# Cross-attention with layer norm: moving K and V placements in the SyncE issue order

**Trace summary.** The page is one execution under the profiler, slowest core; times in us unless marked ns, Lnnn a source line. Parts: engine busy times, 40 slices in busy tenths (PEclk is TensorE's granted clock), DMA queues, the critical chain, the costliest instruction groups (busy, mean ns, idle before and its releaser), DMA issues.

```text
span 616.4 us, 12772 instructions
## 1 busy us (share of the span) xinstructions
PE 592.8 (96%) x3856; PEld 471.9 (77%) x3856; DVE 520.2 (84%) x1060; ACT 507.7 (82%) x1558; POOL 492.1 (80%) x640
## 2 busy tenths in 40 slices
PE   8999988999999999999999999999999999997995
PEld 7878677787868878787878878787887878785763
DVE  5677767888979988888988888888998888898888
ACT  6788858898988889898988989898888988786851
POOL 4577457797987979797997979799797979687784
PEclk9999998999999999999999999999999999999999
DMA  8822444354554645555354555445453543542103
GB/s 279 225 72 51 126 144 129 89 151 119 156 157 113 175 121 162 150 154 157 94 158 117 146 142 153 121 140 158 141 155 90 156 125 117 175 120 78 52 36 120
DMA packets 60756, 82.02 MB, mean 133 GB/s; under 512 B 22544, under 2 KB 23056, under 8 KB 60688
## 3 DMA queue, kind: packets, MB, share of 16 engines
q1 hardware_dynamic: 60688, 81.21, 45.2%
HBM read 39.53 MB, written 16.78 MB: 91 GB/s over the span
## 4 chain that ended last, share of the span: by engine, by line
PE 72%; DVE 9%; POOL 5%; ACT 4%; SPq 4%; DMA 3%; issue 3%; POOLq 0%; DVEq 0%; ACTq 0%
PE bank L439 24%; PE bank L538 22%; PE bank L477 9%; PE bank L488 7%; PE bank L511 4%; PE bank L492 2%; ACT pr L645 2%; PE bank L516 2%; DMA xraw<-xT 2%; DVE al L820 2%; SPq L312 2%; DVE pr L798 1%; ACT ah L616 1%; DMA qs<-qs 1%; DVE nm L804 1%
## 5 line engine op out<-in xcount | busy, mean ns | idle before, releaser
L645 ACT ACTIVATE pr<-pr,nm 128x77 f32<-128x77 f32 x1024 | 270.1, 348 | 40.1 <-DVE nm L804 36.6
L989 POOL TENSOR_TENSOR pn<-pr,rec 128x512 f32<-128x512 f32 x128 | 134.8, 1053 | 74.5 <-DVE rec L813 66.9
L798 DVE SCALAR_TENSOR_TENSOR pr<-msk,bank 128x308 f32<-128x308 uint8 x256 | 109.4, 468 | 30.4 <-PE bank L477 25.0
L811 DVE TENSOR_REDUCE sm<-pr 128x8 f32<-128x616 f32 x128 | 100.6, 786 | 13.9 <-ACT pr L645 13.5
L477 PE MATMUL bank<-ks,qs 128*128 128x234 f32 (+1 forms) x672 | 103.8, 290 | 4.6 <-DVE pr L798 3.6
L804 DVE TENSOR_REDUCE nm<-pr 128x8 f32<-128x616 f32 x128 | 101.8, 795 | 4.4
L439 PE MATMUL bank<-xh,wqh 128*128 128x512 f32 x256 | 101.8, 398 | 1.4 <-POOL xl L974 1.4
L538 PE MATMUL bank<-woh,ah 128*128 128x512 f32 x256 | 101.3, 396 | 1.5 <-DVE al L820 1.4
L616 ACT ACTIVATE ptr<-bank 128x512 f32<-128x512 f32 (+1 forms) x256 | 95.4, 426 | 8.5 <-PE bank L488 8.4
L538 PE MATMUL bank<-woh,al 128*128 128x512 f32 x256 | 100.8, 394 | 0.0
L538 PE MATMUL bank<-wol,ah 128*128 128x512 f32 x256 | 100.8, 394 | 0.0
(11 more groups left out here) (86 smaller groups left out, 918.5 us busy)
## 6 DMA issues: line engine op xcount, KB each, us to landing
qs<-qs SPq DMA_DIRECT2D x336, 64.0 KB, 2.3
xraw<-xT SPq DMA_DIRECT2D x58, 256.0 KB, 3.8
xres<-x SPq DMA_DIRECT2D x58, 256.0 KB, 2.7
out<-y SPq DMA_DIRECT2D x56, 256.0 KB, 2.3
ptr<-xT SPq DMA_DIRECT2D x6, 256.0 KB, 9.5
zt<-x SPq DMA_DIRECT2D x6, 256.0 KB, 4.2
out<-zt SPq DMA_DIRECT2D x6, 256.0 KB, 2.0
ks<-khc SPq DMA_DIRECT2D x36, 38.5 KB, 2.5
```

What stands on the lines that cost most here:

```text
L645: last = nc.scalar.activation(s, s, ACT.Exp, bias=nm[:, t % 2, h:h + 1], scale=1.0)
L798: nc.vector.scalar_tensor_tensor(out=pr[:, 4 * g:4 * g + 4, :], in0=msk[:, m % MR, t % 4, :].unsqueeze(1).broadcast_to([P, 4, LK]), scalar ...
L811: nc.vector.tensor_reduce(sm[:, t % 2, hs], pr[:, hs, :], AX.X, ALU.add).then_inc(v_sum, 1)
L989: nc.gpsimd.tensor_tensor(pn[:, half, 0:4, :].rearrange("p s (e k) -> p (s e) k", e=2), pr[:, hs, 0:KM], rec[:, t % 2, hs].unsqueeze(2).br ...
```

**Old kernel.**

| what | value |
|---|---|
| time, median of 3 | 618.18 us (617.78 to 618.19) |
| the profiled execution's own time / its span | 618.18 us / 616.4 us |
| TensorE (PE) busy over the span | 592.8 us (96%) |
| TensorE busy, 62 to 77 / 77 to 92 / 92 to 108 us | 14.16 / 13.62 / 13.54 us |
| TensorE busy, 108 to 123 / 185 to 308 us | 14.93 / 122.76 us |
| granted TensorE clock, 77 to 92 / 92 to 108 / 108 to 123 us | 1.00 / 0.89 / 1.00 |
| SyncE's first issue of tile 4 (a slice of x) | 62.94 us |
| SyncE's issues for tile 6 | 75.60 to 85.5 us |
| first matmul of the scores of tile 8 in the chain (L477) | 95.20 us |

**Computes.**

```python
# x: [4, 2048, 512], ctx: [4, 77, 512], 16 heads of 32, all float32
q = (x @ wq);  k = (ctx @ wk);  v = (ctx @ wv)          # split in heads
scores = einsum('bhqd,bhkd->bhqk', q, k) / sqrt(32)
scores = where(mask, -inf, scores)
attn = softmax(scores) @ v                              # [4, 2048, 512]
out = attn @ wo + x
return (out - mean) / sqrt(var + 1e-5) * gamma + beta
```

**Patch.** The 12 copies of `place_k(0, ...)` leave the place ahead of tile 0 and are issued at the end of SyncE's tile 4. The two calls of `place_v` for batch 3 move from tiles 14 and 18 to tiles 5 and 6. The loads of gamma and beta move from tile 6 to tile 5. The third V part goes to `vs[:, 2]`, which shares its place with `y[:, 2]`, so `vl` is gone and ScalarE waits for the batch 3 copies before it writes `y[:, 2]`.

```diff
-KS_AT = {10: (1, 0, KN // 2), 12: (1, KN // 2, KN)}
+KS_AT = {4: (0, 0, KN), 10: (1, 0, KN // 2), 12: (1, KN // 2, KN)}
...
-PLACE = {2: ((1, 0), (1, 1)), 3: ((2, 0), (2, 1)), 14: ((3, 0),), 18: ((3, 1),)}
+PLACE = {2: ((1, 0), (1, 1)), 3: ((2, 0), (2, 1)), 5: ((3, 0),), 6: ((3, 1),)}
...
-            vs = early("vs", [P, 2, 4, 2, 2, HD])
+            vs = early("vs", [P, 3, 4, 2, 2, HD])
...
-        vl = sb("vl", [P, 4, 2, 2, HD])
...
             for k in range(2):
                 sp.dma_start(wo_of(k)[:], w_v(wo)[:, k, :]).then_inc(d_wo[k], 16)
-            place_k(0, 0, KN)
             for t in range(T + LAG):
...
-                if t == LAG:
+                if t == 5:
                     sp.wait_ge(g_wo, 2 * KT)
                     sp.dma_start(gam[:], gamma.partition_broadcast(P)).then_inc(d_gb, 16)
                     sp.dma_start(bet[:], beta.partition_broadcast(P)).then_inc(d_gb, 16)
...
+                if o == 2:
+                    act.wait_ge(d_vb[3], 10 * 16)
                 if YS <= o < LAST:
                     act.wait_ge(d_y[o % YS], 16 * (o // YS))
```

More of the change, by code:

```diff
@@ L160, in cross_attention_layernorm @@
         ql = [qs[:, 0, 2]] + [qs[:, blk % 2, 1] for blk in range(1, NBLK)]
-        def v_of(i):
-            return vs[:, i] if i < 2 else vl
         def x_of(n):
@@ L286, in place_v @@
                         sp.dma_start(vm[KM * e + lo:KM * e + lo + n, b].rearrange("p s h d -> p s (h d)"),
-                                     v_of(i)[at:at + n, :, e].rearrange("p s h d -> p s (h d)")).then_inc(d_vb[b], 16)
+                                     vs[at:at + n, i, :, e].rearrange("p s h d -> p s (h d)")).then_inc(d_vb[b], 16)
                     if lo < hi == LK:
@@ L291, in place_v @@
                             sp.dma_start(vr[row + KM - LK:row, b, :, s % 2, :],
-                                         v_of(i)[at + KM - lo:at + LK - lo, s, e]).then_inc(d_vb[b], 16)
+                                         vs[at + KM - lo:at + LK - lo, i, s, e]).then_inc(d_vb[b], 16)
             def spread(seg, src, sig):
@@ L676, in keep_v @@
                 act.wait_ge(p_v, i + 1)
-                keep(v_of(i)[0:n].rearrange("p s e h d -> p (s e h d)"), AVB[i % 2][0:n, :]).then_inc(a_v, 1)
+                keep(vs[0:n, i].rearrange("p s e h d -> p (s e h d)"), AVB[i % 2][0:n, :]).then_inc(a_v, 1)
             def keep_wk(k):
```

**Outcome.** Change in run time: +1.4%.

| kernel | median | lowest to highest | runs |
|---|---|---|---|
| before | 618.18 us | 617.78 to 618.97 us | 4 |
| changed | 626.82 us | 624.43 to 628.36 us | 4 |

The ratio is 1.0135, 95% interval 1.0101 to 1.0169. The profiled execution of the changed kernel took 627.39 us, its span is 625.6 us. 630.7 us was predicted, with a range of 624 to 635 us.

A forecast was written before the change was run, and what follows sets the result against it. TensorE was taken to bound nearly everywhere, SyncE's issuing in tiles 4 to 8. 7.2 + 8.4 - 2.1 - 0.4 = 13.1 us later, nearly all reaching TensorE: 618.2 + 12.5 = about 630.7 us, range 624 to 635 us.

The forecast's parts named there:

- the chain through the slice for tile 7: SyncE's queue, tiles 4 to 8: slice issued at 85.08 us, landing 5.24 us later, would come about 13.1 us later.
- K copies gain nothing ahead of tile 0: Start of SyncE's queue: removing 12 copies, 7.2 us, gives back 0.4 us at most, as the next issue needs V.
- what both groups take in the queue: SyncE, tiles 4 to 6: K adds 7.2 us, V 8.4 us, together 15.6 us, of which about 2.1 us is hidden.
- leaving tiles 14 and 18 brings nothing: Old places of batch 3's V copies: TensorE is fully busy there, so moving them away gains nothing.
- gamma and beta stay ahead of the critical slice: SyncE's queue, tiles 5 and 6: these loads still precede the slice for tile 7; no term in the sum.
- the sum: Slice for ScalarE's tile 7: 15.6 - 2.1 - 0.4 = 13.1 us later; 12.5 us added to 618.2 us.
- the K and V terms: SyncE's queue before the slice for tile 7: 7.2 us for K at tile 4, 8.4 us for V at tiles 5 and 6.
- The rival: Engines far enough ahead, earlier first V copies shorten TensorE's 3.8 us stall: about 616 us; chance of faster 0.04.
- The clock: TensorE, 92 to 108 us: a longer pause may stretch the lower clock of 0.89; no separate size given.

**Why the prediction was right in direction, and where its sum was off.**

**The main cause.** SyncE issues transfers in program order at about 0.6 us each, and in tiles 4 to 6 it is behind. The change puts 12 small K copies (8.0 us of the queue) and 10 small V copies (2 x 4.2 us) ahead of the slices of x that ScalarE must have before it goes on. The slice that it needs ahead of the exponentials of tile 7 landed at 99.22 us instead of 90.32 us, and TensorE began tile 8's scores 8.9 us later; the time rose by 8.6 us. In a kernel with the same transfers in which only this slice was issued earlier, ahead of the second V copies, 4.8 us of the 8.6 us came back, so its place in the queue sets that much. The rest, 3.8 us, stayed, because the slice ahead of it was as late: in that kernel TensorE stood still for 8.1 us behind it alone. That it is the number of issues and not the bytes is shown by a kernel whose K copies moved a quarter of the bytes: the slice was issued at 95.90 us against 95.53 us, and the time was still 7.2 us above the kernel before.

**Right, but incomplete: the chain through the slice for tile 7.** The prediction followed this one slice, and the scores of tile 8 did come as much later as it did. It did not ask about the slice ahead of it, which ScalarE had found ready in the kernel before. In the changed kernel ScalarE waited 7.8 us for that one and 5.4 us for the next, and TensorE's one stall of 3.8 us became two, of 7.2 us and 3.5 us.

**Right: K copies gain nothing ahead of tile 0.** I put the gain there at 0.4 us, since the next issue waits for the first V part. In the changed kernel that issue stood at 30.46 us, and with the K copies put back ahead of tile 0 at 30.58 us: 0.1 us. The changed kernel was 1.6 us early at tile 4 (61.33 us against 62.94 us), but with the K copies put back it was nearly as early (61.75 us), and a kernel that is the kernel before up to tile 5 was earlier still (61.00 us). So this differs from execution to execution and is not the change's doing.

**Right: what both groups take in the queue.** From the first issue of tile 4 to that of tile 5 SyncE took 7.00 us before (62.94 to 69.94 us) and 14.15 us in the changed kernel (61.33 to 75.48 us), so the K copies cost 7.15 us of the queue net, where 7.2 us were forecast. Of the two V groups, 8.5 us with the gaps between issues, 2.1 us vanished in the wait for the q copies of tile 6; the forecast was 8.4 - 2.1 = 6.3 us. The slice was nevertheless issued only 10.45 us later and not 13.1 us: the profiled execution was early at tile 4, and beta's issue took 0.45 us instead of 1.91 us.

**What each group is worth in time depends on the other.** With gamma and beta at tile 5 and neither group moved the kernel took 4.6 us less than before. With the V copies moved as well it was +2.1 us, with the K copies moved instead +6.1 us, with both +8.6 us. So V alone costs 6.7 us and K alone 10.7 us, but both together 13.2 us and not 17.4 us: beside the K copies V adds only 2.5 us, beside the V copies K adds 6.5 us. Part of this shows in the queue: with K moved and V not, the six q copies of tile 6 took 8.74 us, and with five V copies between them 7.9 us, so there the second V group cost nothing. Each of these differences is uncertain by 2 to 3 us.

**Not borne out as it stands: "leaving tiles 14 and 18 brings nothing".** The lateness of the changed kernel falls from 8.9 us at tile 8 to 7.7 us at the last tiles. With the V copies left at tiles 14 and 18 beside moved K copies it does not fall (6.0 us at both places); with only the K copies put back it does (1.9 us to 0.8 us). The kernel before has a wait of TensorE for q copies after tile 14's V copies, and loses 1.0 us in that stretch. From its waits between 162 and 205 us, and its stretches:

```profile
PE bank L477 <- DMA qs<-qs: 1.0, 1, 1.0
```

```profile
154.00:185.00 31.00, 29.95 (x204) 23.55 (x203) 25.77 (x53) 26.73 (x83) 27.94 (x35) 1.00 0.54 156
```

The same stretch of the changed kernel has TensorE busy for 30.93 us:

```profile
154.00:185.00 31.00, 30.93 (x198) 25.76 (x191) 26.80 (x58) 27.99 (x89) 26.72 (x35) 1.00 0.49 141
```

But leaving is not the only way to be rid of this wait. In the kernel before with only gamma and beta moved, the V copies are still at tiles 14 and 18, and TensorE has no such wait and is busy for 30.92 us of these 31 us. What differs there, and why the wait vanished, no run shows.

**The step that failed: "gamma and beta stay ahead of the critical slice".** I took their move by one tile as free. It is a gain that hides part of the loss. In the kernel before, the same move alone gave 612.89 us, 4.6 us faster. With the K and V copies moved but gamma and beta left at tile 6 the kernel took 629.01 us, 11.5 us above the kernel before, where my sum had 12.5 us; the move then gives back 2.9 us (11.5 - 8.6), a difference about as large as its uncertainty, but the traces bear it out. Right behind these two loads the slice for tile 7 takes 5.24 us (before) or 6.70 us to land; with them a tile earlier it takes 3.40 to 4.43 us. The delay then falls on the slice ahead of it (5.59 us in the changed kernel, 3.5 us with gamma and beta at tile 6), but TensorE's two stalls come to 10.6 us in all, against 14.0 us with gamma and beta at tile 6. I had seen the 5.24 us as the slice's own price and had not asked what ran ahead of it.

**Why the sum came out too high.** The slice for tile 7 landed 8.9 us later and not 13.1 us: 1.2 us because the profiled execution was early at tile 4 by more than the 0.4 us forecast, 1.5 us by beta's shorter issue, 1.5 us by the faster landing, and none of these was in the sum. The lateness then fell by 1.2 us near tile 17. The time lies in the range because the K and V terms were right and the range reached 6.7 us below the forecast, not because these gains were foreseen. The first of them is plain luck of the execution.

**The rival.** I gave an earlier start of the first V copies as the way to a faster kernel, at 616 us. It did not happen: that start came 0.65 us earlier (30.46 us against 31.11 us), and TensorE's stalls grew from 3.8 us to 7.2 us and 3.5 us.

**The clock.** After the pause TensorE's granted clock is low for a while in both kernels (mean 0.89 before, 0.73 in the changed kernel between 92 and 108 us, which holds more of the pause itself), and the 12 matmuls of an output projection that follow take 3.94 us in the changed kernel and 3.82 us before, against 2.77 us later. So the longer pause cost hardly more clock than the short one had. With gamma and beta alone moved the same 12 took 2.74 us and the clock stayed at 1.00. The clock is also part of smaller differences between the runs: with the slice for tile 7 issued early, and with K copies of a quarter of the bytes, these 12 took 2.76 us. The Trainium skill ("TensorE: Matmul & The Clock Gate", the part on the HAM clock gate) says that the clock gate has two states, 1.2 GHz for an idle array and 2.4 GHz for a busy one. The traces agree: in the kernel before the slow matmuls come behind a pause of 3.8 us, and with gamma and beta alone moved, where the pause was 0.8 us, there are none.

**What to carry to other kernels.**

An in-order issue queue is an engine with a critical path of its own: count the issues ahead of each transfer that somebody stands still for, and put those transfers first; a small copy costs as much of the queue as a large one. Places where the queue waits for something anyway are free for such copies. Look at every load behind the added issues, not only at the one that is waited for today: here the load ahead of it became late too, and it alone kept 3.8 us of the loss. When a change moves several transfers at once, run each move alone and in pairs: one of the three was a gain of 4.6 us that the other two buried, and the other two cost less together than the sum of each alone.

**What the runs showed of the hardware.**

- **Issue time does not follow bytes.** On SyncE's queue a K copy of 38.5 KB took about 0.60 us, a quarter of it 0.60 us, a q copy of 64 KB 0.5 to 0.6 us, a slice of x of 256 KB 0.43 to 0.60 us, and the smallest of all, a V copy of 3.2 KB, 0.81 to 0.90 us. The Trainium skill ("DMA: Bandwidth & Descriptors", "Issuing engines are not separate DMA queues") says that starting transfers from several engines saves only the time that a sequencer needs to start them, "which is usually small relative to the DMA itself". Here it is not small: a K copy took 2.0 us to land and 0.6 us to issue, and the issues in a row set the time. Starting some from another engine wasn't tried.
- **The loads of gamma and beta slow what follows.** Each spreads one row over 128 partitions and fills 256 KB. Right behind them a slice of 256 KB took 5.2 to 6.9 us to land, in all eight kernels; elsewhere between 58 and 108 us it took 3.2 to 4.9 us. Whether the spreading does it, or only that two loads of this size run right ahead, no run shows: behind one other slice of 256 KB a slice took 4.3 us in the changed kernel. Beta's own issue took 1.91 us in the kernel before, and 0.45 us in the changed kernel; with the two loads back at tile 6 in the changed kernel it took 0.45 us too, so its place alone does not explain it, and that stays open.
